# First-layer attention: down projection moved beside the first pair's exponentials, even row-maximum units, 32-row head loads

## The edit

The eight down projections become steps of the scheduler. They are taken when no other engine is about to run dry, they use bank 7 (that of the values) one at a time, and each waits for the copy of the one before; the first pair's exp units no longer wait for them, those of the second pair do. To make that possible the first pair's probabilities go to other memory (`more`, part of `room`). The 12 max units of a pair become 9, each 512 columns wide, with the same number of matmuls and of VectorE reductions (12) in them. Mix units cover one block of keys and not two. The max units contract over 48 rows and not 50. In DRAM a head's stack has 32 rows and not 34: the two rows of ones are a scratch tensor of their own, loaded once into each k buffer, and the rows of zeros are gone. Lines of context are left out of the diff.

```diff
...
 HSLOT0, NE0 = 6, 9
-MIX_PIECES = 2
+PAIR0_WORK = 2 * NE0 - 5
+MIX_PIECES = 1
 QK_ROWS = 3 * DH0
...
 SCALE0 = DH0 ** -0.5
-PAIR_LOADS = 8 * 16
+PAIR_LOADS, ONES_LOADS = 8 * 16, 2 * 16
...
 HI_ROW = {"q": 0, "k": DH0}
-MEMORY_ROWS = 2 * DH0 + 2
+MEMORY_ROWS = 2 * DH0
...
             n: nc.dram_tensor(f"{n}_stack", (H0, MEMORY_ROWS, T), F32, kind="Internal").ap() for n in "qk"}
+        rope_scratch["ones"] = nc.dram_tensor("ones_stack", (2, T), F32, kind="Internal").ap()
...
         v_all = sb("v_all", [P, NT, H0, 2 * DH0])
-        spare = sb("spare", [P, 4, T], F32R)
+        spare = sb("spare", [P, 2, T], F32R)
...
             sp.dma_start(dst[top:top + DH0, :].bitcast(F32), src[hi:hi + DH0, :]).then_inc(loaded, 16)
-            sp.dma_start(dst[top + DH0:top + STACK_ROWS, :].bitcast(F32), src).then_inc(loaded, 16)
+            sp.dma_start(dst[top + DH0:top + QK_ROWS, :].bitcast(F32), src).then_inc(loaded, 16)
+
+
+def load_ones(sp, ones, k, loaded):
+
+    for h in range(2):
+        row = h * STACK + QK_ROWS
+        sp.dma_start(k[row:row + 2, :].bitcast(F32), ones).then_inc(loaded, 16)
...
     hid_lo_done = sem("hid_lo_done")
-    stored = sem("stored")
+    stored, ones_stored = sem("stored"), sem("ones_stored")
...
     NU = NC * UT
-    STORES = 4 * 2 + 2
+    STORES = 4 * 2
...
-
-            sp.dma_start(rope_scratch["k"][:, 2 * DH0:MEMORY_ROWS, :], d["ones"]).then_inc(stored, 16)
-            sp.dma_start(rope_scratch["q"][:, 2 * DH0:MEMORY_ROWS, :], d["zeros"]).then_inc(stored, 16)
+            sp.dma_start(rope_scratch["ones"], d["ones"]).then_inc(ones_stored, 16)
+            sp.wait_ge(ones_stored, 16)
+            load_ones(sp, rope_scratch["ones"], k_buf[0], early["pair_in"][0])
...
     LOAD = 107
-    pe_max = [2 * LOAD + (114 if diagonal else 0) + WAIT for w, diagonal in max_units]
-    dve_max = [2 * w / 0.96 + 70 for w, _ in max_units]
+    pe_max = [sum(2 * LOAD + (114 if diagonal else 0) for w, diagonal in unit) + WAIT for unit in max_units]
+    dve_max = [sum(2 * w / 0.96 + 70 for w, _ in unit) for unit in max_units]
     pe_exp = [sum(2 * LOAD + 114 * (queries(j, c)[0] == j * P) for j, c in unit) + WAIT for unit in exp_units]
...
     chain, o_free, mixture_free, combined = None, 0.0, 0.0, {}
+    ndown, down_free, downs_over = 0, 0.0, 1e9
     while nexp < pairs * NE_ or nmix[0] < len(mixes) or chain:
...
             need = (2 * p + 1 - ring_heads) // group_heads if 2 * p + 1 >= ring_heads else -1
-            if p in shift_done and (need < 0 or (need, NC - 1) in mixed):
+            if p in shift_done and (need < 0 or (need, NC - 1) in mixed) and (p == 0 or ndown == NT):
                 u = 2 * nexp
-                ready = max(shift_done[p], exp_free[u % 3], exp_free[(u + 1) % 3], mixed.get((need, NC - 1), 0))
+                ready = max(downs_over if p else 0.0, shift_done[p], exp_free[u % 3], exp_free[(u + 1) % 3], mixed.get((need, NC - 1), 0))
                 options.append((ready, act_t, "exp"))
-        if chain:
+        if ndown < NT:
+            options.append((down_free, 1e12, "down"))
+        elif chain:
             options.append((chain[0], -1e8, chain[3]))
...
         hungry = [x for x in now if x[1] < t + NEAR]
-        others = [x for x in now if x[2] == "mix"]
+        others = [x for x in now if x[2] in ("mix", "down")]
         name = (min(hungry, key=lambda x: x[1]) if hungry else others[0] if others else min(now, key=lambda x: x[1]))[2]
...
             nshift += 1
+        elif name == "down":
+            t += 1750 + 2 * TURN
+            pe.append(("down", ndown))
+            act_t = max(act_t, t + LAG) + 480
+            act.append((act_t, "down", ndown))
+            down_free = act_t + BACK
+            ndown += 1
+            if ndown == NT:
+                downs_over, o_free = act_t + 2000, act_t + BACK
         elif name == "exp":
...
     HSLOT = HSLOT0
-    MAX_UNITS = [(i, c) for i in range(NT) for c in range(len(score_chunks(i)))]
+    MAX_UNITS = [[(0, 0), (2, 0)], [(1, 0), (5, 1)], [(3, 0)], [(4, 0)], [(4, 1), (6, 1)], [(5, 0)], [(6, 0)], [(7, 0)],
+                 [(7, 1)]]
     RING = len(MAX_UNITS) + 1
...
     shift_hi, shift_lo = buf("shift_hi", [2 * NT, 2, P], F32R), buf("shift_lo", [2 * NT, 2, P], F32R)
+    inv, inv_wide = buf("inv", [P, 2, TPC * GH]), buf("inv_wide", [P, CH])
+    more = buf("more", [P, 4, CH])
     mixture = room[:, 0, :]
-    probs_room = work
-    probsT = [probs_room[:, n, :] for n in range(HSLOT * NE_ - 2)] + [room[:, 2, :], room[:, 3, :]]
-    inv, inv_wide = buf("inv", [P, 2, TPC * GH]), buf("inv_wide", [P, CH])
+    probsT = [work[:, n, :] for n in range(PAIR0_WORK)] + [more[:, n, :] for n in range(4)] + [room[:, 1, :]]
+    probsT += [work[:, n, :] for n in range(PAIR0_WORK, HSLOT * NE_ - 7)] + [room[:, 2, :], room[:, 3, :]]
     hid_hi, hid_lo, down_sign, down_scale, out_scale = ffn
...
-    MAX_FORMS = [(score_chunks(i)[c][1], score_chunks(i)[c][0] + score_chunks(i)[c][1] == (i + 1) * P)
-                 for i, c in MAX_UNITS]
+    MAX_FORMS = [[(score_chunks(i)[c][1], score_chunks(i)[c][0] + score_chunks(i)[c][1] == (i + 1) * P)
+                  for i, c in unit] for unit in MAX_UNITS]
     PE_STEPS, ACT_STEPS, DVE_STEPS = attention_plan(NPR, MAX_FORMS, EXP_UNITS, queries, HSLOT, (1.8, 1.3))
-
-
-    first_exp = next(n for n, step in enumerate(PE_STEPS) if step[0] == "exp")
-    halves = [("down", (n, half)) for n in range(NT) for half in range(2)]
-    started = PE_STEPS[0:1]
-    for n, step in enumerate(PE_STEPS[1:first_exp]):
-        started += [step] + (halves[0:2] if n % 2 == 0 else [])
-        halves = halves[2 if n % 2 == 0 else 0:]
-    PE_STEPS = started + halves + PE_STEPS[first_exp:]
...
     assert PE_STEPS.index(("join", 0)) > PE_STEPS.index(("spread", (NG - 1, 0)))
-    early_downs = [at[0] for name, at in PE_STEPS[:PE_STEPS.index(("shift", 0))] if name == "down" and at[1] == 1]
-    assert ACT_STEPS[0] == ("shift", 0)
-    ACT_STEPS = [("down", n) for n in early_downs] + ACT_STEPS[0:1] + [
-        ("down", n) for n in range(len(early_downs), NT)] + ACT_STEPS[1:]
...
         return probsT[head % HSLOT * NE_ + n]
+
+    def down_out():
+        return bank[:, O_BANK, 0:D]
...
                 load_pair(sp, rope_scratch, pair, q_buf[pair], k_buf[pair], pair_in[pair])
+                load_ones(sp, rope_scratch["ones"], k_buf[pair], pair_in[pair])
             sp.dma_start(early["wk_raw"][:], d["w_k1"][0]).then_inc(early["wk_in"], 16)
...
                         act.wait_ge(down_scaled, n - 1)
-                    nc.scalar.activation(ffn_out[:, n % 2, :], bank[:, E_BANK + n % 4, 0:D], ACT.Copy,
+                    nc.scalar.activation(ffn_out[:, n % 2, :], down_out(), ACT.Copy,
                                          scale=out_scale[:, 0:1]).then_inc(down_copied, 1)
...
                     p, n = at
-                    i, c = MAX_UNITS[n]
-                    w, first = score_chunks(i)[c][1], S_BANK + slot_of(p, n)
-
+                    first, col = S_BANK + slot_of(p, n), 0
                     dve.wait_ge(scored, p * (RING - 1) + n + 1)
-                    nc.vector.tensor_reduce(maxes[:, p % 2, c, :, i], bank[:, first:first + 2, 0:w], AX_X, ALU.max,
-                                            negate=True).then_inc(maxed, 1)
+                    for i, c in MAX_UNITS[n]:
+                        w = score_chunks(i)[c][1]
+                        last = nc.vector.tensor_reduce(maxes[:, p % 2, c, :, i], bank[:, first:first + 2, col:col + w],
+                                                       AX_X, ALU.max, negate=True)
+                        col += w
+                    last.then_inc(maxed, 1)
                     if n == RING - 2:
...
         def _(pe):
-            def rows(h):
-                return slice(h * STACK, h * STACK + STACK_ROWS)
+            def rows(h, count):
+                return slice(h * STACK, h * STACK + count)
...
                     q, k = q_buf[p % NB], k_buf[p % NB]
-                    i, c = MAX_UNITS[n]
-                    low, w = score_chunks(i)[c]
...
                     if n == 0:
-                        pe.wait_ge(pair_in[p % NB], (p // NB + 1) * PAIR_LOADS)
+                        pe.wait_ge(pair_in[p % NB], (p // NB + 1) * PAIR_LOADS + ONES_LOADS)
                     if p * RING + n >= 2:
                         pe.wait_ge(maxed, p * RING + n - 1)
-                    diagonal = low + w == (i + 1) * P
-                    for h in range(2):
-                        out = bank[:, S_BANK + slot_of(p, n) + h, 0:w]
-                        last = nc.tensor.matmul(out, q[rows(h), i * P:(i + 1) * P], k[rows(h), low:low + w], start=True,
-                                                stop=not diagonal)
-                    if diagonal:
-                        masked([bank[:, S_BANK + slot_of(p, n) + h, w - P:w] for h in range(2)], False, scored)
-                    else:
-                        last.then_inc(scored, 1)
```

(42 more changed lines are left out.)

## The computation

```python
def _L0_attn_ref(X, Wq, Wk, Wv, Wo):
    B, T, D, H = (2, 256, 256, 16)
    DH = D // H
...
    Qr = _rope(Qh, cos, sin)
    Kr = _rope(Kh, cos, sin)
    scores = jnp.einsum('bhqd,bhkd->bhqk', Qr, Kr) * DH ** (-0.5)
    causal = jnp.triu(jnp.ones((t, t), dtype=bool), 1)
    scores = jnp.where(causal, jnp.finfo(scores.dtype).min, scores)
    pattern = jax.nn.softmax(scores, axis=-1)
    heads = jnp.einsum('bhqk,bhkd->bqhd', pattern, Vh).reshape(b, t, d)
    return heads @ Wo.T
...
def _L0_ffn_ref(x, up_weight, down_weight, up_scale, down_scale, output_scale):
...
    hidden = jnp.einsum('bsd,hd->bsh', x, up_w) * up_scale
    hidden = jax.nn.relu(hidden)
    out = jnp.einsum('bsh,dh->bsd', hidden, down_w) * down_scale
    return out * output_scale
...
x = L0_attn_X
xn = _layernorm(x, axis=-1)
x = x + _L0_attn_ref(xn, ...) + _L0_ffn_ref(xn, ...)
xn = _layernorm(x, axis=-1)
x = x + _L1_attn_ref(xn, ...) + _L1_ffn_ref(xn, ...)
```

## Baseline

| | |
|---|---|
| median of 3 runs | 477.9 us (476.73 to 497.5) |
| profiled execution, its time | 477.01 us |
| profiled execution, span of the slowest core (core 5) | 475.0 us |
| spans of the 8 cores | 466.3 to 475.0 us |
| mean granted TensorE clock of the cores | 0.91 to 0.921 |
| TensorE busy (matmul) | 403.5 us, 85% |
| VectorE busy | 292.1 us, 62% |
| ScalarE busy | 188.1 us, 40% |
| GpSimd busy | 58.7 us, 12% |

### One profiled run, no edit

How to read it: one execution, slowest core, us unless ns; L and a number is a source line. 1 busy time by engine, 2 the same in 40 slices (tenths; PEclk the granted TensorE clock), 3 DMA queues, 4 the chain that set the end, 5 groups by cost and what they waited for, 6 DMA issues and landing times. The chain is left out here.

```text
span 475.0 us, 6709 instructions; the slowest of 8 cores (466.3 to 475.0 us)
## 1 busy us (share of the span) xinstructions
PE 403.5 (85%) x2576; PEld 276.7 (58%) x2576; DVE 292.1 (62%) x567; ACT 188.1 (40%) x341; POOL 58.7 (12%) x48
## 2 busy tenths in 40 slices
PE   0779729899998887997897965687999999999996
PEld 0569628766445435444455754454768777667764
DVE  3779935575775647655016878996973883522532
ACT  1346601264654536546522451353236236322121
POOL 0345004500000000000001044240300310000000
PEclk9998959955997989797699995998999999999999
DMA  7916422101111021100002932122122012400372
GB/s 204 317 48 191 160 76 96 45 1 53 34 57 49 31 65 24 49 3 3 0 1 87 345 122 72 57 67 66 39 74 90 0 44 90 140 26 0 107 262 74
DMA packets 13022, 38.82 MB, mean 82 GB/s; under 512 B 2656, under 2 KB 4448, under 8 KB 12704
## 3 DMA queue, kind: packets, MB, share of 16 engines
q1 hardware_dynamic: 12992, 38.41, 25.1%
HBM read 33.82 MB, written 4.59 MB: 81 GB/s over the span
## 5 line engine op out<-in xcount | busy, mean ns | idle before, releaser
L780 DVE TENSOR_REDUCE b_maxes<-bank 128x2 f32<-128x1024 f32 (+2 forms) x96 | 88.5, 953 | 53.6 <-PE bank L835 38.6
L760 ACT ACTIVATE work<-bank 128x512 f32<-128x512 f32 x140 | 75.6, 597 | 68.7 <-PE bank L835 49.1
L1720 PE MATMUL bank<-xT_hi,spare 128*128 128x512 f32 x128 | 44.2, 413 | 10.0 <-DVE work L1564 9.5
L924 PE MATMUL bank<-work,v_all 128*32 128x512 f32 (+3 forms) x372 | 42.3, 571 | 0.3 <-DVE heads L811 0.3
L905 PE MATMUL bank<-xT_hi,xT_lo 50*128 50x512 f32 (+3 forms) x120 | 32.2, 466 | 8.6 <-DMA xT_hi<-b_shift_lo 5.7
L1720 PEld LDWEIGHTS bank<-xT_hi,spare 128*128 128x128 f32 x128 | 25.0, 195 | 16.4 <-issue 10.2
L853 PE MATMUL bank<-xT_lo,xT_hi 50*128 50x512 f32 (+3 forms) x120 | 31.4, 479 | 0.6 <-DVE b_maxes L780 0.4
L905 PEld LDWEIGHTS bank<-xT_hi,xT_lo 50*128 50x128 f32 x120 | 17.0, 215 | 23.2 <-ACT work L760 8.9
L1681 POOL TENSOR_TENSOR spare<-wk_raw,spare 128x1024 fp32r<-128x1024 f32 x4 | 9.4, 2361 | 167.3 <-ACT spare L1435 167.3
L835 PE MATMUL bank<-ident_bf,mask_bf 64*128 64x128 bf16 x256 | 28.4, 259 | 0.0
L1471 ACT COPY heads<-bank 128x512 f32<-128x512 f32 x16 | 9.4, 585 | 45.8 <-PE bank L1798 45.8
(11 more groups left out here) (188 smaller groups left out, 798.4 us busy)
## 6 DMA issues: line engine op xcount, KB each, us to landing
work<-in_gu SPq DMA_DIRECT2D x8, 768.0 KB, 4.5
work<-in_down SPq DMA_DIRECT2D x8, 384.0 KB, 3.4
wk_raw<-in_w_k SPq DMA_DIRECT2D x4, 512.0 KB, 8.2
work<-in_w_q SPq DMA_DIRECT2D x4, 512.0 KB, 9.1
work<-in_w_v SPq DMA_DIRECT2D x4, 512.0 KB, 3.5
work<-in_w_o SPq DMA_DIRECT2D x4, 512.0 KB, 3.8
xT_hi<-q_stack SPq DMA_DIRECT2D x10, 136.0 KB
xT_lo<-k_stack SPq DMA_DIRECT2D x10, 136.0 KB
```

The source lines that it names most:

```text
L760: nc.scalar.activation(probs(head, n), bank[:, E_BANK + t % 3, :], ACT.Exp, scale=SCALE0).then_inc(exped, 1)
L780: nc.vector.tensor_reduce(maxes[:, p % 2, c, :, i], bank[:, first:first + 2, 0:w], AX_X, ALU.max, negate=True).then_inc(maxed, 1)
L924: last = nc.tensor.matmul(bank[32 * h:32 * h + 32, O_BANK, first - c * CH:end - c * CH], v_all[:, j, g * GH + h, :], src, start=(j == 0), ...
L1720: last = nc.tensor.matmul(place(step, part), a[:, k, rows], b[:, k, cols], start=(k == 0 and n == 0), stop=(k == KT - 1 and n == 2))
```

## On the chip

Faster: a run takes 4.1% less time than it did.

| | before | after |
|---|---|---|
| median | 477.3 us | 457.9 us (456.19 to 458.19, 4 runs) |
| ratio | | 0.959, 95% interval 0.956 to 0.963 |
| profiled execution, its time | 477.01 us | 457.88 us |
| span of the slowest core | 475.0 us | 455.8 us (cores: 444.2 to 455.8) |

The change makes the kernel 19.4 us faster, where 8.4 us had been forecast.

The account below looks back on a forecast made before the run. TensorE was taken to set the pace from 68 to 240 us, with one long gap ahead of that. 477.9 - 4.9 (start) - 2 (down projections) - 1 (units, blocks, contraction) - 0.5 (clock) = 469.5 us, range 462 to 477.

Parts of the forecast that it names:

- The gap at the start: Before TensorE's first max unit: 32-row loads land before 60 us, TensorE starts near 62.9 and not 67.8, saving 4.9 us.
- The down projections beside the exponentials: At the exp units: down projections fill waits for the shift's DMA, 8.7 us in all, of which 2 us come back.
- Even units and single blocks: In the max and value matmuls: even units, single blocks and the 48-row contraction together save about 1 us.
- The clock: TensorE's fall to 0.50 behind 94 to 96 us may go or come elsewhere with downs spread out; counted 0.5 us.
- The strongest way to a slower kernel: Down projections in one bank wait, 8 times 1 us; half clock adds 6 us: near 484 us; over 2% slower 0.05.

## Afterwards

### Why the kernel became faster, and why the forecast was too small

**The main cause.** The kernel became 19.4 us faster (477.3 to 457.9). In the median of the eight cores 6.1 us of it come from the start, and 16.2 us from the stretch between the first max unit (TensorE's scores for the row maxima) and the last value matmul, 178.0 to 161.8 us. The stretch shrank because the scheduler, given nine even row-maximum units per pair of heads and value units of one block, makes an order in which TensorE hardly ever waits: on the slowest core it waited 4.9 us in all behind its start, against 15.6 us before. With 32-row loads and the down projections ahead of the exponentials in both, the stretch is 177.9 us with twelve uneven units and blocks of two, and 161.8 us with nine even units and single blocks: 16.1 of the 16.2 us. Taken back one at a time, twelve units make it 169.8 us and blocks of two 169.2. This holds only with the 32-row loads: the same even units and single blocks on the 34-row loads have a stretch of 191.8 us, and the kernel took 491 to 493 us against 475 to 480, as TensorE then waited 12.5 us (on one core) for the k stacks of later pairs.

**The gap at the start (forecast 4.9 us): right in its cause, somewhat small.** TensorE had stood 11.0 us in front of its first max unit, with the DMA engines at a share of 0.13 and 51 GB/s. The forecast took this for 34 rows spread over two of sixteen engines, and held that a block boundary behind VectorE's last splits would keep 6 of the 11 us. The first max unit moved from 67.9 to 61.8 us in the median of the cores, and with the 32-row loads alone to 62.4 us, which took 5.6 us off the cores' spans (471.6 to 466.0). What is left of the gap is 5.4 us of passage between blocks, with the DMA idle from 60 us on. The Trainium skill, "DMA: Bandwidth & Descriptors", section "Why a DMA increments its semaphore by 16 and not by 1", says that a transfer runs on the largest number of engines up to 16 that divides the slowest dimension of both its sides; that makes 2 for 34 rows and 16 for 32. By that rule, the trace agrees: a share of 0.13 is two of sixteen, and with 32 rows it is 0.73 to 0.82.

**The down projections beside the exponentials (forecast 2 us of waits taken back): wrong.** With the eight of them put back ahead of the first exp unit the stretch is 161.8 us, the same as with the move, and the kernel took 456.6 us in all. Exponentials that start at 84.7 and not at 89.6 us don't shorten a stretch in which TensorE is the one that is never free. The waits for the shift's DMA (it writes the row maxima into the q stack, and the exp units need them) did fall, from 8.7 to 2.2 us, but through another part: with the down projections put back they are 0.9 us on one core.

**Even units and single blocks (forecast, with the 48-row contraction, 1 us together): the step that failed.** They are worth 16.1 us together, and 8.0 and 7.4 us when taken back one at a time; the 48-row contraction, in a kernel with the 32-row loads alone, left the stretch at 177.9 us against 178.0. The forecast gave no working for its 1 us and said that the parts remove no work from TensorE. The work is indeed the same: 1488 matmuls, 12 reductions a pair, VectorE 100.56 and 100.09 us busy. What it left out is what a coarser cut does to an order fixed in advance. (a) Twelve units need three more handovers a pair through two pairs of banks. Handed over as twelve in the order made for nine, they let TensorE wait 8.9 us for VectorE on one core, whose stretch was 174.8 us; a core with nine units and about as much half clock had 166.0. (b) When the scheduler knows of twelve, it reaches the shift later: one to three exp units of the pair ahead are left to cover the shift's DMA, where with nine there are three to five. The waits for that DMA then are 6.6 us and not 2.2, and with twelve handed over in the order for nine they are 1.5 us, so they come from the order. (c) With value units of two blocks TensorE waited 3.8 us for ScalarE and not about 1. Such units need more exponentials ready at once and leave fewer small pieces for a gap; that this is the reason is read from the order and not tested apart.

**The clock (forecast 0.5 us): too small.** Within the stretch TensorE was at 1.2 GHz for 52.9 us before and for 34.9 us after. Among the cores of the kernel after, one with 25.3 us at half clock has a stretch of 157.7 us and one with 44.8 us has 166.0, some 0.4 us for each. By that the 18 us less are worth about 7 us, as an estimate, and the shorter waits about 9. How far the one brings the other is open: the order with even units and single blocks on slow loads had 78.9 us at half clock, the order for nine handed over in twelve units 72.3, but with twelve units in their own order the stretch was 8.0 us longer at the same time at half clock, 34.1 us. One fall is seen directly, with the slow loads: TensorE stood still for a late k stack at 162 to 164 us, the granted clock went from 0.98 to 0.50, and it was still 0.50 at 168 to 170 us, with TensorE busy again. That each fall follows such a wait isn't shown.

**The strongest way to a slower kernel (484 us, by single-bank down projections that wait for their copies): did not come.** The waits that would tell of it aren't in the profile after. The way that was really there had been missed: a faster order catches up with slow loads. The 32-row loads, counted for the start alone, are what let the rest of the change work.

### What to carry to other kernels

Where an order is fixed ahead of time, read what stands between a result and its use in that order, not only the busy times: with two exp units of the pair ahead left behind the shift the waits for its DMA were 8.7 us, with three to five 2.2 us. Try units of one size that fills the buffer which hands them over. Before a schedule is tightened, measure how long the loads behind it take, against what the scheduler assumes (here 4.5 us for a pair's loads), and not only whether something waits for them now: loads that landed over 10 us behind their last issue, and that no later pair had waited for, cost 12.5 us on one core once the order came to them sooner. A change of several parts must be tested with each left out.

### What the runs showed of the hardware

- Loads of 34 rows of 4 KB ran at a DMA share of 0.13 and 51 to 53 GB/s; windows with the 32-row loads show 0.73 to 0.82 and 164 to 215 GB/s.
- Eight cores with the same program and data of the same shape differ by up to 8.3 us over one stretch of 160 us (157.7 and 166.0). The time at half clock goes with it (25.3 and 44.8 us), while TensorE was idle for 5.9 and 5.4 us. The metric is the slowest core: between the profiled executions its span fell by 19.2 us and that of the median core by 24.0.
- From core to core, each us at half clock went with about 0.4 us more of the stretch, (166.0 - 157.7) / (44.8 - 25.3).
